# A GNN message-passing kernel: index rows broadcast by DMA to 128 partitions instead of by DMA to 4 and a shuffle

## The chip, the cores and the metric

One core of a Trainium2 chip runs the whole kernel. The metric is device microseconds of one execution; the profiled execution has a span (first to last instruction) and a time of its own, which is a little longer.

## The reference, cut to what matters

There are 50,000 nodes with 512 features and 12,500 edges (src, dst). For each edge, the rows of both its nodes are layer-normalised and cut at zero, joined to 1024 numbers, multiplied by a weight of 1024 x 512, and cut at zero again; the messages are summed at the src node and added to x.

```python
h = jnp.maximum(_layernorm(x), 0.0)
x_ij = jnp.concatenate([h[src], h[dst]], axis=1)          # 12500 x 1024
m_ij = jax.nn.relu(x_ij @ W.T + b)                        # 12500 x 512
out = x + jax.ops.segment_sum(m_ij, src, num_segments=50000)
```

The edges are sorted by dst, so equal src values may lie in any two tiles; within two neighbouring tiles they are summed on chip, and the rest by adds in memory.

## The kernel before, in words

The edges are cut into 98 tiles of 128 (TILES, the last one padded), one edge per partition. All engines run their own written-out order, coupled by semaphores; in each engine's loop a step s works on several tiles at once (s+2 down to s-3), and two neighbouring tiles form a pair.

SyncE loads the indices, the weights (four loads) and the bias, and then copies x to out in 125 pieces of 800 KB, memory to memory, never more than three in flight (line 168, COPY_AHEAD). GpSimd gathers the two rows of each edge (gather(t), line 186; 8 buffers, XS, so tile t waits until ACT has centred tile t-8), first for tiles 0 to 55 and then, from tile 56 on, interleaved with the adds: seven pairs of adds to eight gathers. add(pair), line 202, adds two tiles of summed messages to rows of out with an indirect DMA. The first add waits for all copies; each later pair waits until the pair before has landed. 13 pairs of adds are left after the last gather.

DVE takes statistics of tile s+2, adds the bias to the products of tile s-1 (add_bias, line 281, into zb), compares the sources of tile s-1 (same_source), computes the reciprocal deviation of tile s+2 (scales), the low parts of tile s+1 (ht_lo) and the low part of the message of tile s-1. ACT copies the transposed high parts (ht_hi), the high part of the message, the deviation, centres and divides tile s+2, and on odd steps copies two tiles of sums into a ring of 52 slots (store_sums). TensorE transposes tile s+1, makes 24 matmuls of 128 x 512 for tile s, and on even steps six matmuls that sum the messages of two tiles by source.

same_source needs, on every partition, the 256 source numbers of the pair as a row. In the kernel before, ACT loads them (load_row, line 382) to partitions 0, 32, 64 and 96 of one of four buffers (row_lanes, ROWS), and at the first tile of each pair DVE spreads them to all partitions with a stream shuffle into the one src_row (line 288). The comparison itself (line 297) writes `same`; line 299 counts earlier equal sources in `found`. ACT issues a load in its odd steps, behind store_sums and ahead of divide in the order of its program, for the pair of tile s+5.

Of the kernel before, what the change touches and what calls it, by code (L numbers as in the profile page):

```python
# [5 lines left out]
def gnn_message_passing_kernel(  # L6
# [9 lines left out]
    F32 = mybir.dt.float32  # L16
    F32R = mybir.dt.float32r
    I32 = mybir.dt.int32
    ALU = mybir.AluOpType
    ACT = mybir.ActivationFunctionType  # L20

    P = 128
    N, D = x.shape
# [9 lines left out]
    XS = 8  # L33
    RING = 52
    FIRST_ADD = 56
    ROWS = 4
    LANES = 32
    COPY_RUNS = 16
    COPY_ROWS = COPY_RUNS * 25
    COPIES = N // COPY_ROWS  # L40
# [6 lines left out]
    with ctx:  # L47
        def sb(name, shape, dt):
            return ctx.enter_context(nc.sbuf_tensor(name, shape, dt))
# [4 lines left out]
        def sem(name):  # L54
            return ctx.enter_context(nc.semaphore(name))
# [27 lines left out]
        h = sb("h", [P, 2, SIDES, D], F32)  # L83
        ht_hi = sb("ht_hi", [P, 2, SIDES, KD * P], F32R)
        ht_lo = sb("ht_lo", [P, 2, SIDES, KD * P], F32R)
        row_lanes = sb("row_lanes", [P, ROWS, 2 * P], I32)
        src_row = sb("src_row", [P, 2 * P], I32)


        same = sb("same", [P, 3, P], F32R)  # L90
        found = sb("found", [P, 2 * P], F32)
        count = sb("count", [P, 2], F32)
        move = sb("move", [P, 2], F32)
        zb = sb("zb", [P, OUT], F32)
        m_hi = sb("m_hi", [P, 2, OUT], F32R)
        m_lo = sb("m_lo", [P, 2, OUT], F32R)

# [13 lines left out]
        eps_made = sem("eps_made")  # L111
        spare_made = sem("spare_made")
        x_arrived = [sem(f"x_arrived{b}") for b in range(XS)]
        lanes_made = sem("lanes_made")
        row_arrived = [sem(f"row_arrived{b}") for b in range(ROWS)]
        row_spread = sem("row_spread")
        scattered = sem("scattered")
        src_cast = sem("src_cast")
        w_hi_ready = sem("w_hi_ready")
# [55 lines left out]

        @block.gpsimd
        def _(pool):

            def gather(t):
                b = t % XS  # L180
                if t >= XS:
                    pool.wait_ge(centred, SIDES * (t - XS + 1))
                for s, (nodes, loaded) in enumerate(((src_i, src_loaded), (dst_i, dst_loaded))):
                    if t == 0:
                        pool.wait_ge(loaded, 16)
                    nc.gpsimd.indirect_dma_start(  # L186
                        out=xg[:, b, s, :], out_offset=None, in_=x,
                        in_offset=bass.IndirectOffsetOnAxis(ap=nodes[:, t:t + 1], axis=0),
                        bounds_check=last_node, oob_is_err=False).then_inc(x_arrived[b], 16)

            def add(pair):

                if pair == 0:
                    pool.wait_ge(spare_filled, 16)
                    for j in range(COPY_SLOTS):
                        pool.wait_ge(copied[j], 16 * (COPIES // COPY_SLOTS))
                else:
                    pool.wait_ge(scattered, 32 * pair)
                pool.wait_ge(add_ready, 2 * pair + 2)
                for t in (2 * pair, 2 * pair + 1):  # L200
                    pool.wait_ge(ring_filled, t + 1)
                    nc.gpsimd.indirect_dma_start(  # L202
                        out=out, out_offset=bass.IndirectOffsetOnAxis(ap=add_i[:, t:t + 1], axis=0),
                        in_=ring[:, t % RING, :], in_offset=None, bounds_check=last_row,
                        compute_op=ALU.add).then_inc(scattered, 16)

            nc.gpsimd.memset(row_lanes[:, :, :], 0).then_inc(lanes_made, 1)
            last_node = pool.to_reg(N - 1)
            last_row = pool.to_reg(N + 2 * P - 1)
            nc.gpsimd.iota(spare_i[:, :], pattern=[[P, 2]], base=N, channel_multiplier=1).then_inc(spare_made, 1)  # L210
            nc.gpsimd.memset(eps[:, :], EPS).then_inc(eps_made, 1)
            nc.gpsimd.memset(identity[:, :], 0.0).then_inc(consts, 1)
            nc.gpsimd.memset(earlier[:, :], 1.0).then_inc(consts, 1)
            pool.wait_ge(consts, 2)
            nc.gpsimd.affine_select(out=identity[:, :], in_=identity[:, :], compare_op=ALU.not_equal, fill=1.0,
                                    base=0, pattern=[[-1, P]], channel_multiplier=1).then_inc(consts, 1)
            nc.gpsimd.affine_select(out=earlier[:, P:2 * P], in_=earlier[:, P:2 * P], compare_op=ALU.is_gt,
                                    fill=0.0, base=0, pattern=[[-1, P]], channel_multiplier=1
                                    ).then_inc(consts, 1)
            for t in range(FIRST_ADD):  # L220
                gather(t)

            added = 0
            for t in range(FIRST_ADD, TILES):
                while added < min((t - FIRST_ADD + 1) * 7 // 8, (t - 7) // 2):
                    add(added)
                    added += 1
                gather(t)
            for pair in range(added, PAIRS):
                add(pair)  # L230
            pool.wait_ge(scattered, 16 * TILES)

        @block.vector
        def _(dve):
# [41 lines left out]
            def add_bias(t, b):  # L276
                dve.wait_ge(mm_done, t + 1)
                if not isinstance(t, int):

                    dve.wait_ge(stats_done, SIDES * (t + 4))  # L280
                nc.vector.tensor_tensor(zb[:, :], z_ps[b][:, :], bias_bc[:, :], ALU.add).then_inc(biased, 1)  # L281

            def same_source(t, m):

                b = m % 2
                if b == 0:
                    dve.wait_ge(row_arrived[m // 2], 2 * (t - m) + 16)
                    nc.vector.stream_shuffle(src_row[:, :], row_lanes[:, m // 2, :], [0] * LANES
                                             ).then_inc(row_spread, 2)
                    dve.wait_ge(row_spread, t + 2)  # L290
                if not (isinstance(t, int) and t < 2):
                    dve.wait_ge(agg_done, t - 1)

                width = (b + 1) * P
                row = src_row[:, 0:width]
                mine = src_f[:, bass.ds(t, 1)]
                nc.vector.tensor_scalar(same[:, b:2 * b + 1, :].rearrange("p a j -> p (a j)"), row, mine, None,
                                        ALU.is_equal).then_inc(same_ready, 1)
                nc.vector.scalar_tensor_tensor(out=found[:, 0:width], in0=row, scalar=mine,  # L299
                                               in1=earlier[:, 2 * P - width:], op0=ALU.is_equal, op1=ALU.mult,  # L300
                                               accum_out=count[:, b:b + 1]).then_inc(counted, 1)
# [10 lines left out]

            def message_low(t, b):
                dve.wait_ge(mhi_ready, t + 1)
                nc.vector.scalar_tensor_tensor(out=m_lo[:, b, :], in0=zb[:, :], scalar=0.0,  # L315
                                               in1=m_hi[:, b, :].bitcast(F32), op0=ALU.max, op1=ALU.subtract
                                               ).then_inc(mlo_ready, 1)

# [60 lines left out]
        def _(act):  # L379
            def load_row(t, slot):  # L380

                act.dma_start(row_lanes[0::LANES, slot, :],
                              src_rows[0:1, bass.ds(t * P, 2 * P)].to_broadcast([P // LANES, 2 * P])
                              ).then_inc(row_arrived[slot], 16)

            def w_high_parts(first, end):
# [34 lines left out]
            def message_high(t, b):  # L421
                act.wait_ge(biased, t + 1)
                if not (isinstance(t, int) and t < 2):
                    act.wait_ge(agg_done, t - 1)
                nc.scalar.activation(m_hi[:, b, :], zb[:, :], ACT.Relu).then_inc(mhi_ready, 1)  # L425

            def store_sums(t, again):

# [8 lines left out]
            def step(s, m, again=False):  # L437

                b = m % 2

                def has(d):
                    return not isinstance(s, int) or 0 <= s + d < TILES
                if has(1):
                    high_parts(s + 1, 1 - b)
                if has(-1):
                    message_high(s - 1, 1 - b)
                if has(2):
                    deviation(s + 2, b)
                    centre(s + 2, (m + 2) % XS)
                if b and has(-3):  # L450
                    store_sums(s - 3, again)
                if b and has(-3) and has(2 * ROWS - 2):

                    act.wait_ge(counted, s - 1)
                    load_row(s + 2 * ROWS - 3, (m - 3) % XS // 2)
                if has(2):
                    divide(s + 2, b)

            act.wait_ge(lanes_made, 1)
            for pair in range(ROWS):  # L460
                load_row(2 * pair, pair)
            act.wait_ge(eps_made, 1)

            nc.scalar.activation(warm[:, :], eps[:, :], ACT.Sqrt)
# [121 lines left out]
```

## Time and profile before

| what | value |
|---|---|
| median of 3 runs | 763.07 us (762.69 to 763.6) |
| the profiled execution, its time | 763.6 us |
| the profiled execution, its span | 761.9 us |
| TensorE matmul busy | 709.6 us, 93% |
| DVE busy | 591.7 us, 78% |
| ACT busy | 469.3 us, 62% |
| GpSimd busy | 364.6 us, 48% |
| mean granted TensorE clock | 0.973 |
| DMA packets, bytes | 35750, 182.72 MB |
| row_lanes loads | 49, 4.0 KB each |

Busy time is what an engine worked, of the span. The clock is the granted share of TensorE's full speed. A DMA share is the mean busy share of the core's 16 DMA engines; a queue's share is the time of its packets over 16 engines' time. Queue 0 carries the gathers and adds of GpSimd, queue 1 the DMAs that SyncE issues, queue 10 those of ACT. "ACTq" and "SPq" stand for the issuing of a DMA by the sequencer of ACT or SyncE.

### The profile page before, as it was taken

Reading aid. Unit: us, or ns where it says so; the run is one execution under the profiler, and the core shown is the slowest. Engines: PE = TensorE matmul, PEld = TensorE weight load, DVE = VectorE, ACT = ScalarE, POOL = GpSimd, SP = SyncE. Lnnn points to the kernel's source line nnn. Section 1 sums busy time; section 2 is a strip of 40 time slices with the busy share of each in tenths; the row PEclk is TensorE's granted clock in tenths of the full one; section 3 lists DMA queues with packets and bytes.
Section 4 is the critical chain, followed back from the end, with each engine's and each line's share of the span. In section 5 each row is a group of like instructions: output and inputs, shape, how many; then the busy total and the mean of one; then the engine's idle time right before and its main releaser. Section 6 shows DMA issues by size and latency. Waiting matters only on the chain.

```text
span 761.9 us, 13354 instructions
## 1 busy us (share of the span) xinstructions
PE 709.6 (93%) x3430; PEld 582.9 (77%) x3430; DVE 591.7 (78%) x1972; ACT 469.3 (62%) x892; POOL 364.6 (48%) x305
## 2 busy tenths in 40 slices
PE   1899999999999999999999999999999999999920
PEld 1688888888888888888888888888888888888810
DVE  4788888888788788788788788788888788888510
ACT  4675765765765765765765765765765766666400
POOL 7722322322223223323077777777777777743433
PEclk9899999999999999999999999999999999999965
DMA  6999999999999999999868787878878777856564
GB/s 232 393 366 353 350 370 368 365 369 365 347 371 360 362 374 356 361 375 369 306 115 141 159 136 141 152 150 132 156 138 150 147 134 143 147 68 80 61 79 55
DMA packets 35750, 182.72 MB, mean 240 GB/s; under 512 B 7306, under 2 KB 7502, under 8 KB 33720
## 3 DMA queue, kind: packets, MB, share of 16 engines
q0 software_dynamic: 29792, 77.00, 49.3%
q1 hardware_dynamic: 5552, 105.39, 35.8%
q10 hardware_dynamic: 392, 0.20, 0.1%
q14 instruction: 12, 0.10, 0.0%
q8 instruction: 2, 0.03, 0.0%
HBM read 156.96 MB, written 128.61 MB: 375 GB/s over the span
## 4 chain that ended last, share of the span: by engine, by line
PE 83%; DMA 7%; issue 5%; POOL 3%; ACT 1%; DVE 0%; SPq 0%; POOLq 0%
PE z_ps L513 22%; PE z_ps L514 22%; PE z_ps L515 22%; PE ht_ps L497 10%; DMA out<-ring,add_i 6%; POOL out L202 2%; PE agg_ps L525 1%; PE agg_ps L531 1%; PE agg_ps L526 1%; PE agg_ps L527 1%; PE agg_ps L530 1%; PE agg_ps L528 1%; POOL xg L186 1%; DMA xg<-x,dst_i 1%; DMA src_i<-src_cols 0%
## 5 line engine op out<-in xcount | busy, mean ns | idle before, releaser
L513 PE MATMUL z_ps<-w_hi,ht_hi 128*128 128x512 f32 x784 | 319.8, 408 | 2.9 <-DVE ht_lo L273 2.9
L514 PE MATMUL z_ps<-w_lo,ht_hi 128*128 128x512 f32 x784 | 311.3, 397 | 0.0
L515 PE MATMUL z_ps<-w_hi,ht_lo 128*128 128x512 f32 x784 | 311.0, 397 | 0.0
L397 ACT CAST ht_hi<-ht_ps 128x512 fp32r<-128x512 f32 x196 | 105.5, 589 | 235.7 <-PE ht_ps L497 235.7
L202 POOL DMA_INDIRECT out<-ring,add_i x98 | 157.9, 1611 | 124.0 <-DMA out<-ring,add_i 84.7
L186 POOL DMA_INDIRECT xg<-x,src_i x98 | 103.5, 1057 | 235.2 <-ACT h L406 220.3
L515 PEld LDWEIGHTS z_ps<-w_hi,ht_lo 128*128 128x128 f32 x784 | 148.1, 189 | 36.0
L513 PEld LDWEIGHTS z_ps<-w_hi,ht_hi 128*128 128x128 f32 x784 | 148.4, 189 | 34.7 <-DVE ht_lo L273 3.3
L514 PEld LDWEIGHTS z_ps<-w_lo,ht_hi 128*128 128x128 f32 x784 | 148.6, 190 | 31.7
L240 DVE BATCH_NORM_STATS2 stats<-xg 128x6 f32<-128x512 f32 x196 | 125.6, 683 | 8.2 <-issue 3.8
L413 ACT ACTIVATE h<-h,rstd 128x512 f32<-128x512 f32 x196 | 131.5, 725 | 0.6 <-DVE rstd L267 0.5
L406 ACT ACTIVATE h<-xg,neg_mean 128x512 f32<-128x512 f32 x196 | 130.5, 719 | 0.0
L273 DVE TENSOR_TENSOR ht_lo<-ht_ps,ht_hi 128x512 fp32r<-128x512 f32 x196 | 126.2, 686 | 0.0
L497 PE MATMUL ht_ps<-identity,h 128*128 128x128 f32 x784 | 103.3, 276 | 15.6 <-ACT h L413 15.6
L186 POOL DMA_INDIRECT xg<-x,dst_i x98 | 101.0, 1030 | 29.9 <-issue 29.9
L497 PEld LDWEIGHTS ht_ps<-identity,h 128*128 128x128 f32 x784 | 92.9, 143 | 28.8 <-issue 12.9
L281 DVE TENSOR_TENSOR zb<-z_ps,bias_bc 128x512 f32<-128x512 f32 x98 | 67.8, 691 | 13.4 <-PE z_ps L515 10.3
L254 DVE RECIPROCAL rough<-std 128x2 f32<-128x2 f32 x98 | 16.2, 166 | 71.0 <-ACT std L418 70.9
L425 ACT ACTIVATE m_hi<-zb 128x512 fp32r<-128x512 f32 x98 | 63.2, 645 | 10.5 <-PE agg_ps L528 5.4
L315 DVE SCALAR_TENSOR_TENSOR m_lo<-zb,m_hi 128x512 fp32r<-128x512 f32 x98 | 67.0, 684 | 0.0
L434 ACT COPY ring<-agg_ps 128x512 f32 (+1 forms) x98 | 52.3, 590 | 3.1 <-PE agg_ps L528 2.9
L299 DVE SCALAR_TENSOR_TENSOR found<-src_row,src_f,earlier 128x128 f32<-128x128 int32 x98 | 40.3, 412 | 0.0
(43 smaller groups left out, 419.0 us busy)
## 6 DMA issues: line engine op xcount, KB each, us to landing
out<-x SPq DMA_DIRECT2D x125, 800.0 KB, 8.4
ring<-w_t SPq DMA_DIRECT2D x4, 512.0 KB, 6.8
xg<-x,src_i POOLq DMA_INDIRECT x98, 8.4
xg<-x,dst_i POOLq DMA_INDIRECT x98, 22.8
out<-ring,add_i POOLq DMA_INDIRECT x98
row_lanes<-src_rows ACTq DMA_DIRECT2D x49, 4.0 KB
out<-x SPq DMA_DIRECT2D x1, 512.0 KB, 13.6
bias_bc<-bias SPq DMA_DIRECT2D x1, 256.0 KB, 12.7
```

The costliest lines, as they stand in the source:

```text
L186: nc.gpsimd.indirect_dma_start(out=xg[:, b, s, :], out_offset=None, in_=x, in_offset=bass.IndirectOffsetOnAxis(ap=nodes[:, t:t + 1], axis= ...
L202: nc.gpsimd.indirect_dma_start(out=out, out_offset=bass.IndirectOffsetOnAxis(ap=add_i[:, t:t + 1], axis=0), in_=ring[:, t % RING, :], in_o ...
L240: nc.vector.bn_stats(stats[:, b, s, :], xg[:, m, s, :]).then_inc(stats_done, 1)
L273: nc.vector.tensor_tensor(ht_lo[:, b, s, :], ht_ps[b][s][:, :], ht_hi[:, b, s, :].bitcast(F32), ALU.subtract).then_inc(lo_ready, 1)
L281: nc.vector.tensor_tensor(zb[:, :], z_ps[b][:, :], bias_bc[:, :], ALU.add).then_inc(biased, 1)
L397: nc.scalar.copy(ht_hi[:, b, s, :], ht_ps[b][s][:, :]).then_inc(hi_ready, 1)
L406: nc.scalar.activation(h[:, b, s, :], xg[:, m, s, :], ACT.Relu, bias=neg_mean[:, b, s:s + 1]).then_inc(centred, 1)
L413: nc.scalar.activation(h[:, b, s, :], h[:, b, s, :], ACT.Copy, scale=rstd[:, b, s:s + 1]).then_inc(h_ready, 1)
L497: last = nc.tensor.transpose(ht_ps[b][s][:, k * P:(k + 1) * P], h[:, b, s, k * P:(k + 1) * P], identity[:, :])
L513: nc.tensor.matmul(z_ps[b][:, :], hi, w_hi[:, c, :], start=(c == 0), stop=False)
L514: nc.tensor.matmul(z_ps[b][:, :], hi, w_lo[:, c, :], start=False, stop=False)
L515: last = nc.tensor.matmul(z_ps[b][:, :], lo, w_hi[:, c, :], start=False, stop=(c == K - 1))
```

## The change

row_lanes, its memset on GpSimd, its semaphore and the shuffle go. src_row has two buffers, one per pair, and ACT loads each with a DMA that writes the 256 numbers to all 128 partitions. Two loads stand ahead of the loop instead of four, and in step s the load is for the pair of tile s+1 instead of s+5. DVE waits for the load's semaphore at each tile, and reads the buffer directly. zb has two buffers. GpSimd's two register loads (last_node, last_row) move ahead of its other work.

```diff
-    ROWS = 4
-    LANES = 32
...
-        row_lanes = sb("row_lanes", [P, ROWS, 2 * P], I32)
-        src_row = sb("src_row", [P, 2 * P], I32)
+        src_row = sb("src_row", [P, 2, 2 * P], I32)
...
-        zb = sb("zb", [P, OUT], F32)
+        zb = sb("zb", [P, 2, OUT], F32)
...
-            nc.gpsimd.memset(row_lanes[:, :, :], 0).then_inc(lanes_made, 1)
...
-                nc.vector.tensor_tensor(zb[:, :], z_ps[b][:, :], bias_bc[:, :], ALU.add).then_inc(biased, 1)
+                nc.vector.tensor_tensor(zb[:, b, :], z_ps[b][:, :], bias_bc[:, :], ALU.add).then_inc(biased, 1)
...
-                b = m % 2
-                if b == 0:
-                    dve.wait_ge(row_arrived[m // 2], 2 * (t - m) + 16)
-                    nc.vector.stream_shuffle(src_row[:, :], row_lanes[:, m // 2, :], [0] * LANES
-                                             ).then_inc(row_spread, 2)
-                    dve.wait_ge(row_spread, t + 2)
+                b, row_slot = m % 2, m // 2 % 2
+
+                dve.wait_ge(row_arrived[row_slot], 4 * (t - m) + 16 * (m // 4) + 16)
...
-                row = src_row[:, 0:width]
+                row = src_row[:, row_slot, 0:width]
...
-                act.dma_start(row_lanes[0::LANES, slot, :],
-                              src_rows[0:1, bass.ds(t * P, 2 * P)].to_broadcast([P // LANES, 2 * P])
+                act.dma_start(src_row[:, slot, :],
+                              src_rows[0:1, bass.ds(t * P, 2 * P)].to_broadcast([P, 2 * P])
                               ).then_inc(row_arrived[slot], 16)
...
-                if b and has(-3) and has(2 * ROWS - 2):
+                if b and has(-2) and has(2):
 
                     act.wait_ge(counted, s - 1)
-                    load_row(s + 2 * ROWS - 3, (m - 3) % XS // 2)
+                    load_row(s + 1, (m + 1) // 2 % 2)
...
-            act.wait_ge(lanes_made, 1)
-            for pair in range(ROWS):
-                load_row(2 * pair, pair)
+            load_row(0, 0)
+            load_row(2, 1)
```

## Rows read from the trace of the kernel before

**Rows 1.** The page's chain that ended last, by engine, share of the span.

```profile
PE 83%; DMA 7%; issue 5%; POOL 3%; ACT 1%; DVE 0%; SPq 0%; POOLq 0%
```

**Rows 2.** Three windows: start:end, length, busy per engine; clock, DMA share, GB/s.

```profile
60.00:160.00 100.00, 100.00 (x490) 82.28 (x490) 82.61 (x279) 66.05 (x126) 28.41 (x28) 1.00 1.00 365
400.00:650.00 250.00, 250.00 (x1224) 205.79 (x1223) 209.65 (x696) 163.49 (x312) 183.33 (x139) 1.00 0.79 144
660.00:760.00 100.00, 68.14 (x321) 55.07 (x319) 50.00 (x167) 38.50 (x73) 40.94 (x27) 0.84 0.57 73
```

**Rows 3.** Timeline near the end: start, duration, engine, line, work, idle before.

```profile
650.27 1.33 ACT L406 ACTIVATE h<-xg,neg_mean 128x512 f32<-128x512 f32 x2
657.62 1.09 POOL L186 DMA_INDIRECT xg<-x,src_i  x1 [0.30 <-ACT h L406]
661.34 1.62 POOL L202 DMA_INDIRECT out<-ring,add_i  x1 [1.29 <-DMA out<-ring,add_i]
751.04 1.56 POOL L202 DMA_INDIRECT out<-ring,add_i  x1 [3.91 <-DMA out<-ring,add_i]
```

**Rows 4.** Timeline around the first add.

```profile
374.35 0.52 SPq L168 DMA_DIRECT2D out<-x  x1
...
357.34 1.00 POOL L186 DMA_INDIRECT xg<-x,src_i  x1 [4.15 <-ACT h L406]
...
382.35 1.63 POOL L202 DMA_INDIRECT out<-ring,add_i  x1 [22.69 <-issue]
...
386.16 1.09 POOL L186 DMA_INDIRECT xg<-x,src_i  x1 [0.31 <-issue]
```

**Rows 5.** The view of line 168: who waited for it, us, times.

```profile
  POOL out L202: 22.7, 1
```

**Rows 6.** DMA queues and issues, window 60 to 370 us.

```profile
DMA packets 10996, 112.76 MB, mean 364 GB/s; under 512 B 3292, under 2 KB 3380, under 8 KB 9263
...
q1 hardware_dynamic: 3457, 88.53, 73.6%
q0 software_dynamic: 7359, 24.10, 26.4%
...
out<-x SPq DMA_DIRECT2D x108, 800.0 KB, 8.4
```

**Rows 7.** DMA queues, window 67.5 to 69.2 us: packets, MB, share of 16 engines.

```profile
q10 hardware_dynamic: 8, 0.00, 0.9%
```

**Rows 8.** Timeline: the loop's first two row loads.

```profile
47.81 0.58 ACTq L382 DMA_DIRECT2D row_lanes<-src_rows  x1
...
62.02 0.52 ACTq L382 DMA_DIRECT2D row_lanes<-src_rows  x1
```

**Rows 9.** Timeline of ACT, DVE and TensorE, 205 to 220 us.

```profile
205.45 0.52 ACTq L382 DMA_DIRECT2D row_lanes<-src_rows  x1
206.07 0.17 DVE L254 RECIPROCAL rough<-std 128x2 f32<-128x2 f32 x1 [1.28 <-ACT std L418]
208.10 1.36 ACT L413 ACTIVATE h<-h,rstd 128x512 f32<-128x512 f32 x2
210.09 1.03 PE L497 MATMUL ht_ps<-identity,h 128*128 128x128 f32 x8
218.43 0.44 DVE L288 STREAM_SHUFFLE src_row<-row_lanes 128x256 int32<-128x256 int32 x1
219.12 0.29 DVE L297 TENSOR_SCALAR same<-src_row,src_f 128x128 fp32r<-128x128 int32 x1 [0.25 <-DVE src_row L288]
```

**Rows 10.** Timeline of GpSimd: the first gather.

```profile
3.97 1.21 POOL L186 DMA_INDIRECT xg<-x,src_i  x1 [0.90 <-DMA src_i<-src_cols]
```

**Rows 11.** Gathers' time to land, 60 to 100 and 400 to 650 us; statistics 57.

```profile
DMA to landing us min/median/max: 23.6/31.0/49.9
...
DMA to landing us min/median/max: 3.7/4.4/4.7
...
416.26 1.28 DVE L240 BATCH_NORM_STATS2 stats<-xg 128x6 f32<-128x512 f32 x2
```

More of the change, by code:

```diff
@@ L113, in gnn_message_passing_kernel @@
         x_arrived = [sem(f"x_arrived{b}") for b in range(XS)]
-        lanes_made = sem("lanes_made")
-        row_arrived = [sem(f"row_arrived{b}") for b in range(ROWS)]
-        row_spread = sem("row_spread")
+        row_arrived = [sem(f"row_arrived{b}") for b in range(2)]
         scattered = sem("scattered")
@@ L177, in _ @@
         def _(pool):
+            last_node = pool.to_reg(N - 1)
+            last_row = pool.to_reg(N + 2 * P - 1)
             def gather(t):
@@ L205, in add @@
                         compute_op=ALU.add).then_inc(scattered, 16)
-            nc.gpsimd.memset(row_lanes[:, :, :], 0).then_inc(lanes_made, 1)
-            last_node = pool.to_reg(N - 1)
-            last_row = pool.to_reg(N + 2 * P - 1)
             nc.gpsimd.iota(spare_i[:, :], pattern=[[P, 2]], base=N, channel_multiplier=1).then_inc(spare_made, 1)
@@ L314, in message_low @@
                 dve.wait_ge(mhi_ready, t + 1)
-                nc.vector.scalar_tensor_tensor(out=m_lo[:, b, :], in0=zb[:, :], scalar=0.0,
+                nc.vector.scalar_tensor_tensor(out=m_lo[:, b, :], in0=zb[:, b, :], scalar=0.0,
                                                in1=m_hi[:, b, :].bitcast(F32), op0=ALU.max, op1=ALU.subtract
@@ L424, in message_high @@
                     act.wait_ge(agg_done, t - 1)
-                nc.scalar.activation(m_hi[:, b, :], zb[:, :], ACT.Relu).then_inc(mhi_ready, 1)
+                nc.scalar.activation(m_hi[:, b, :], zb[:, b, :], ACT.Relu).then_inc(mhi_ready, 1)
             def store_sums(t, again):
```

## The prediction, made before the changed kernel ran

> **What bounds the kernel now.** I read the chain of waits first, then a table of windows. It gives TensorE 83% [rows 1], and TensorE is busy without a gap in both of the windows that I show, 60 to 160 and 400 to 650 us [rows 2], so the first reading is "bound by matmuls". The end contradicts it: GpSimd issues the last pair of adds at 751.04 us [rows 3]. So I read GpSimd's timeline. One idle stretch stands out, 22.69 us ahead of the first add, put down to "issue" [rows 4]. The view of line 168 names who was waited for: the copy of x to out [rows 5]. The last of the 125 copies is issued at 374.35 us and the first add starts at 382.35 us, 8.0 us later [rows 4], which is a copy's time to land (median 8.4 us) [rows 6]. From there GpSimd is one chain. Each pair of adds waits until the pair before has landed: 36 pairs from 382.35 to 661.34 us take 7.75 us each, and the 12 steps from 661.34 to 751.04 us take 7.48 us each [rows 3, 4]. Does the chain ever wait for TensorE's side? The last gather, of tile 97, may start when ACT has centred tile 89, at 650.27 + 1.33 = 651.6 us; it starts at 657.62 us [rows 3]. It is 6.0 us late on its own account; the 0.30 us put down to ACT is the ordinary gap between two issues. So the end is the landing of the last copy plus about 379.5 us of add chain (761.9 - 382.35), and TensorE has 6 us of slack.
>
> What sets the landing of the last copy? From 60 to 370 us the 16 DMA engines are full (73.6% and 26.4% of their time by two queues) and move 112.76 MB at 364 GB/s [rows 6]. In that stretch whatever is added to the DMA engines pushes the copies back.
>
> **What the change removes.** 49 shuffles of 0.44 us on DVE, with the gap behind them 0.69 us per pair of tiles (218.43 to 219.12 us, where the comparison starts) [rows 9]. DVE still waits 1.28 us for ACT's deviation in the next operations [rows 9], and TensorE has no gap: gain 0. The memset of row_lanes on GpSimd: the first gather then waits 0.90 us more for src_i [rows 10], so an earlier finish buys nothing. The second zb buffer removes a conflict that the order on DVE already excluded: message_low(t), the last reader of zb, precedes add_bias(t+1) on the same engine. Gain 0.
>
> **What it adds, in the copy phase.** Each row load goes from 4 partitions x 1 KB to 128 x 1 KB, 131 KB instead of 4 KB; on each engine 8 packets of 1 KB and one for the semaphore. The price in engine time, from three rows. The stretch as a whole: 131,072 B / 364 GB/s = 0.36 us of all 16 engines [rows 6]. The copies' own queue: 73.6% of 16 x 310 us is 3651 us for 88.53 MB, 41 ns per KB, so 0.34 us per load [rows 6]. The old row load: 0.9% of 16 x 1.7 us is 0.245 us for its 4.1 KB, 60 ns per KB, so 0.49 us [rows 7]; but that one pays a semaphore packet with every KB, the new one with every eighth. I take 0.38 us, near the bulk rate, and keep 0.34 and 0.49 as ends.
>
> How many? The change moves no issue in time: the issue stands at the same point of ACT's step, for tile s+1 instead of s+5. In the loop they come every 14.33 us from 47.81 us on [rows 8, 9]: 23 by 374 us and a 24th at 377 us, while the late copies still run. 24 x 0.38 = 9.1 us, less 0.4 us for the old loads (24 x 0.015 us): **8.7 us**, between 7.8 and 11.4. No gather takes part in the extension, as the 57th is issued at 357.34 us and the next waits behind the first add [rows 4]. The two loads ahead of the loop run while the first gathers and weights come in, beside src_i, on which the first gather waits [rows 10]: 2 x 0.38 = 0.76 us at most, 0 at least, and I take **0.4 us**; a gain is excluded, as src_i is asked for no earlier.
>
> The Trainium skill (DMA: Bandwidth & Descriptors, "Anatomy of one DMA") prices the data part of a DMA at its bytes over 436 GB/s, which would be 0.30 us a load and 6.8 us in place of 8.7; the stretch shows 364 GB/s with full engines [rows 6], so the rows decide.
>
> **What it adds, in the add phase.** 23 loads remain. The engines have a share of 0.79 there, and 0.57 once the gathers have ended [rows 2]. A load costs time only when it stands in front of an add that GpSimd waits for. With only adds left, the engines work 0.57 x 7.48 = 4.3 us of each step, so about half of the loads meet one: 23 x 0.38 x 0.5 = **4 us**, with bounds of 0 (all fall beside) and 8.7 (all in front).
>
> **The new wait.** The row is now loaded one pair ahead instead of four. A load issued at 205.45 us is needed by DVE where the shuffle stands now, at 218.43 us, 13.0 us later [rows 9]. Behind DVE's wait stand same, the count, rstd for ACT's divide, and ht_lo for the next products. Cover before TensorE notices: 0.69 us of the shuffle's slot; 1.28 us of DVE's wait for the deviation (reciprocal at 206.07 us); about 1 us that rstd is ahead of the divide at 208.10 us (five short operations from 206.07 us); and 1.3 us between the first half of the divide (208.8) and its transposes at 210.09 us [rows 9]. So TensorE waits once a load takes over 13.0 + 4.3 = 17.3 us. How long does it take? The small load issued at 62.02 us has its 8 packets between 67.5 and 69.2 us [rows 7, 8]: 5.5 us to the first and 1.7 us between engines. Nine packets on one engine need turns. The gather queue got 7359/16 packets in 310 us, one per 0.67 us [rows 6]; with as many turns, nine take 6 us, and the load lands after 5.5 + 6 + 1.7 = 13 us. I take no cost, with DVE waiting a little and TensorE not. Gathers: the slowest of 60 to 100 us landed after 49.9 us, with a lead of about 57 us (eight tiles of 7.17 us) [rows 11]. If the new queue's turns push them beyond that, TensorE lags by some us and has 6 + 13 us of cover (below). Gather 57 moves from 386.16 to some 395 us, lands after 4.4 us, and is wanted at 416.26 us [rows 4, 11].
>
> **Sum.** 0.4 + 8.7 + 4 = 13.1 us. Profiled execution: span 761.9 + 13.1 = 775.0 us, and its time 763.6 + 13.1 = 776.7. That execution is 0.5 us above the median of 763.07, so I predict **776 us**, 1.7% slower. The terms' ends (7.8 to 20.9) give 771 to 784.
>
> **Rivals.** (B) *The wait takes over.* If the load's queue gets only as many turns as the copies' queue (3457/16 packets, one per 1.43 us [rows 6]), nine take 12.9 us and the load lands after 20 us: 2.8 us of TensorE stall per pair, some 20 pairs in the copy phase, 56 us of lag, less the 6 us of cover: 813 us. It decides from a lag of 6 + 13 = 19 us in all, some 0.9 us per pair. For it: gathers of nearly the same shape take up to 49.9 us [rows 11]. Against: those stand behind other gathers in their own queue, the row loads behind none. The Trainium skill (same page, "Queues, rings and completion order") has each engine go round its queues and drain a whole packet of some 9 to 17 descriptors before it switches. By that all nine would go in one turn and the load would land after some 8 us, with no stall; no row here shows nine descriptors of this queue together. Chance 0.15.
> (C) *The loads cost the copies nothing.* A packet's time may contain waiting on memory rather than on the engine, and a row read 128 times is a small read; then the loads fill gaps and the copies land as now, at 382 us. The time would be 763 to 767 us, the cost of the add phase alone, so not slower where that is nought. For it: the page's share counts a packet's whole duration. Against: the two queues' shares add up to 100.0% over 310 us [rows 6]. It decides where the last copy lands before 384 us. Chance 0.13.
> (D) Faster, by a start or an end that no row shows: 0.04. The forecast has the other 0.68.
>
> Less than 0.2% (1.5 us) can't be told from no change. Slower: the forecast, B, and 0.05 of C, 0.88; same 0.08; faster 0.04. The range 767 to 790 leaves out most of B and the low part of C, 0.2 in all.
>
> **What would show it.** The first add near 391.5 us, with GpSimd's wait before it grown from 22.7 to some 32 us; a DMA share still 1.00 before it; queue 10 near 144 packets per load and 0.38 us per load and engine; add steps on average 0.08 us longer; DVE's waits for the row below 2 us; TensorE without gaps. The forecast is wrong if the first add stays at 382 us, if TensorE shows gaps that add up to over 19 us, or if the add steps grow by over 0.2 us each.

## The result: 4.9% slower, and the profile after

The changed kernel takes 795.4 to 821.4 us in four timed runs (median 808.8), the kernel before 763.2 us. Executions differ in state, so the ratio of 1.049 (95% interval 1.037 to 1.062) compares the faster ones, 795.4 and 806.3 us, with 763.2 us, and the profiled execution, a slower one of 808.76 us with a span of 807.0 us, serves for order and places. The forecast was 776 us, the range 767 to 790. Repeated on another chip the ratio was 1.048 (1.042 to 1.055).

GpSimd first, as in [rows 3, 4]. From the timeline of the changed kernel, GpSimd and ACT (start, duration, engine, line, work, idle before):

```profile
408.52 1.01 POOL L183 DMA_INDIRECT xg<-x,src_i  x1 [4.14 <-ACT h L397]
...
411.15 1.63 POOL L199 DMA_INDIRECT out<-ring,add_i  x1 [0.30 <-issue]
...
701.45 1.33 ACT L397 ACTIVATE h<-xg,neg_mean 128x512 f32<-128x512 f32 x2
...
703.06 1.09 POOL L183 DMA_INDIRECT xg<-x,src_i  x1 [1.75 <-ACT h L397]
...
796.25 1.56 POOL L199 DMA_INDIRECT out<-ring,add_i  x1 [4.09 <-DMA out<-ring,add_i]
```

Ahead of the first add the idle time is 0.30 us, where it was 22.69 us: the copies no longer set its start. The gather of tile 56 does, which waits for ACT's tile 48; it is issued at 408.52 us instead of 357.34, a lag of 51.2 us. The last gather has its wait back too: 1.75 us for ACT, which centres tile 89 at 701.45 instead of 650.27 us, again 51.2 us later. The gather itself is 45.4 us later (703.06 against 657.62), and the span 45.1 us longer. So the loss of this execution is a lag of TensorE's side of 51.2 us, less the 6 us of slack that [rows 3] showed.

That is not the only way to the same loss. In the profiled execution of the repetition (span 799.2 us), the first add and the last gather are:

```profile
411.86 1.63 POOL L199 DMA_INDIRECT out<-ring,add_i  x1 [27.04 <-issue]
...
693.89 1.09 POOL L183 DMA_INDIRECT xg<-x,src_i  x1 [0.30 <-issue]
```

Here GpSimd waits 27.04 us for the copies, the first add starts 29.5 us later than the 382.35 us of [rows 4] (on a chip where the kernel before takes 769.1 us, so some of it is the chip's), and the last gather waits for nothing. TensorE's side lags too (the gather of tile 56 starts at 382.32 us, 25.0 us late), but that lag does not reach the end. So in the first execution the gathers set the end, and in the repetition the copies do.

Where does the lag of the first execution arise? Windows of the changed kernel (columns as in [rows 2]), and below them two windows of the kernel before:

```profile
12.00:60.00 48.00, 32.79 (x135) 26.70 (x136) 28.95 (x94) 26.24 (x50) 22.99 (x23) 0.86 1.02 374
60.00:160.00 100.00, 94.64 (x448) 75.83 (x447) 69.87 (x232) 60.69 (x112) 26.11 (x26) 0.98 1.00 356
160.00:260.00 100.00, 84.69 (x382) 68.45 (x381) 65.09 (x215) 52.54 (x98) 22.27 (x22) 0.93 0.97 350
260.00:370.00 110.00, 103.84 (x490) 83.12 (x489) 79.77 (x266) 67.94 (x127) 29.18 (x28) 0.98 0.98 351
410.00:650.00 240.00, 240.00 (x1176) 197.38 (x1175) 195.87 (x635) 157.93 (x301) 166.27 (x126) 1.00 0.77 147
...
220.00:225.00 5.00, 5.00 (x16) 4.14 (x15) 4.64 (x17) 4.45 (x8) 1.07 (x2) 0.50 0.96 306
```

```profile
12.00:60.00 48.00, 41.49 (x179) 33.95 (x180) 36.74 (x115) 30.23 (x57) 24.66 (x25) 0.93 1.02 378
60.00:370.00 310.00, 310.00 (x1518) 255.25 (x1518) 257.10 (x867) 204.93 (x392) 85.36 (x84) 1.00 1.00 364
```

TensorE, full before (the second fence), now has 26.8 us of gaps between 60 and 370 us, and is full again once the copies have gone (from 410 us on). Its granted clock falls too, to 0.93 from 160 to 260 us; in the one stretch shown, 220 to 225 us, it is busy throughout at 0.50, which is 1.2 instead of 2.4 GHz, after it had worked 2.09 us of the five before. What each is worth can be estimated from the counts of matmuls. TensorE does 1518 in 310 us before, 4.90 per us; the changed kernel does 198 fewer between 60 and 370 us, 40.4 us of work, of which the gaps are 26.8 us and the lower clock the other 13.6 us. The 44 fewer between 12 and 60 us are 9.0 us more. That makes 49.4 of the 51.2 us, all ahead of the end of the copies.

What did it wait for? From the waits of the changed kernel, 30 to 395 us (engine, line, whom it waited for; us, times, longest):

```profile
DVE same L288 <- DMA src_row<-src_rows: 43.5, 11, 6.3
DVE stats L234 <- DMA xg<-x,dst_i: 29.3, 7, 6.4
PE ht_ps L487 <- ACT h L404: 27.0, 10, 10.4
```

Two kinds of DMA are late: the rows (43.5 us) and the gathers (29.3 us). One late row, issue and use:

```profile
260.28 0.34 ACTq L373 DMA_DIRECT2D src_row<-src_rows  x1
...
279.53 0.39 DVE L288 TENSOR_SCALAR same<-src_row,src_f 128x128 fp32r<-128x128 int32 x1 [3.54 <-DMA src_row<-src_rows]
```

It came after 19.2 us. And the DMA queues of 60 to 370 us, beside [rows 6]:

```profile
DMA packets 12223, 109.26 MB, mean 352 GB/s; under 512 B 3224, under 2 KB 5656, under 8 KB 10524
...
q1 hardware_dynamic: 3396, 86.79, 73.2%
q0 software_dynamic: 6088, 19.94, 21.0%
q10 hardware_dynamic: 2735, 2.49, 4.1%
```

In this execution the copies' queue gave up almost nothing (88.53 to 86.79 MB, 73.6 to 73.2%), and the gathers' queue fell from 24.10 to 19.94 MB, from 26.4 to 21.0%. In the repetition it was the copies that gave up more:

```profile
q1 hardware_dynamic: 3213, 82.34, 70.2%
q0 software_dynamic: 6768, 22.17, 24.7%
q10 hardware_dynamic: 2888, 2.63, 4.6%
```

Part of the gathers' fall is an effect of the lag and not its cause, as a gather is issued only once ACT has centred the tile eight before. The rows took, in the first execution, 4.1% of 4960 us = 203 us for 2735/144 = 19 loads, which is 0.67 us per load and engine, not 0.38.

### The profile page after: what moved, and what is told of

It reads as the page before. It is cut to its first block, busy times and chain, and to the rows that moved or that the text cites. A ratio compares the mean times of both kernels' runs of the same rounds, so it can differ in the third digit from the quotient of the medians.

```text
span 807.0 us, 13243 instructions
## 1 busy us (share of the span) xinstructions
PE 724.0 (90%) x3430; PEld 588.0 (73%) x3430; DVE 572.9 (71%) x1874; ACT 475.8 (59%) x892; POOL 364.6 (45%) x304
## 4 chain that ended last, share of the span: by engine, by line
DMA 37%; PE 22%; issue 12%; POOL 12%; DVE 8%; another core or an unknown queue 5%; ACT 3%; ACTq 0%; DVEq 0%; SPq 0%; POOLq 0%
DMA out<-ring,add_i 21%; DMA src_row<-src_rows 14%; POOL out L199 9%; PE z_ps L503 5%; PE z_ps L504 5%; PE z_ps L505 5%; PE ht_ps L487 3%; POOL xg L183 3%; DVE ht_lo L267 1%; DMA ring<-w_t 1%; DVE stats L234 1%; DVE m_lo L306 1%; DVE zb L275 1%; ACT h L397 1%
## 5 line engine op out<-in xcount | busy, mean ns | idle before, releaser
L487 PE MATMUL ht_ps<-identity,h 128*128 128x128 f32 x784 | 109.4, 284 | 41.9 <-ACT h L404 41.8
L487 PEld LDWEIGHTS ht_ps<-identity,h 128*128 128x128 f32 x784 | 95.6, 147 | 59.7 <-ACT h L404 32.6
L288 DVE TENSOR_SCALAR same<-src_row,src_f 128x128 fp32r<-128x128 int32 x98 | 32.6, 332 | 48.1 <-DMA src_row<-src_rows 43.5
```

Source lines behind the costliest of these rows:

```text
L487: last = nc.tensor.transpose(ht_ps[b][s][:, k * P:(k + 1) * P], h[:, b, s, k * P:(k + 1) * P], identity[:, :])
```

## The experiments

Not every chip gives the kernel before the same time (medians of 762.5 to 770.3 us in these runs), so times are compared as ratios to the kernel before on the same chip. Places in a trace shift too: small_lead1, as fast as the kernel before on its chip, has its first add at 387.08 us and not at 382.35, so some 5 us between first adds of different chips mean nothing. extra_act, extra_sp, p64_lead4 and before_copy4 ran where the kernel before takes 762.5 us, as in the first measurement.

**Size and lead apart.** The first theory was rival B in pure form: the row is late because its lead is one pair. Four kernels, on one chip.

Wide loads, old lead, shuffle kept (wide_lead4):

```diff
-                act.dma_start(row_lanes[0::LANES, slot, :],
-                              src_rows[0:1, bass.ds(t * P, 2 * P)].to_broadcast([P // LANES, 2 * P])
+                act.dma_start(row_lanes[:, slot, :],
+                              src_rows[0:1, bass.ds(t * P, 2 * P)].to_broadcast([128, 2 * P])
```

> The kernel before with its four buffers, its shuffle and its lead of four pairs, but each row load goes to all 128 partitions (131 KB instead of 4 KB). Late-row theory: TensorE's lag in the changed kernel comes from a load that takes 13 to 19 us to land while it is wanted after 13 us; with four pairs of lead (56 us) no row is late, DVE waits 0 us for a row, and only the DMA time is left: the first add near 391 us, 772 to 784 us in all. Crowding theory: the loads' extra packets hold back the gathers, whatever the lead; then DVE waits 20 us or more for gathers and the time is 790 to 820 us. Free-load theory: 763 to 767 us.

Small loads, lead of one pair (small_lead1):

```diff
-                if b and has(-3) and has(2 * ROWS - 2):
+                if b and has(-3) and has(2):
...
-                    load_row(s + 2 * ROWS - 3, (m - 3) % XS // 2)
+                    load_row(s + 1, (m + 1) % XS // 2)
...
-            for pair in range(ROWS):
+            for pair in range(2):
```

> The kernel before with its small loads to 4 partitions and its shuffle, but two loads ahead of the loop and a lead of one pair, as in the changed kernel. Late-row theory: the small load has landed 7 us after its issue, under the 13 us; 763 us, within 0.2% of before. If a lead of one pair is too short for any load: over 775 us, with waits of DVE for the row.

Both edits together (wide_lead1):

> The kernel before with both: 128 partitions and a lead of one pair, the shuffle kept. Late-row theory: as the changed kernel, 795 to 825 us, with some 10 waits of DVE for the row in the copy phase; the shuffle's 0.69 us per pair makes it up to 15 us slower than the changed kernel, as DVE is on the path once it waits. Crowding theory: as wide_lead4 within its scatter. If the removed shuffle or the second zb buffer caused the loss: 772 to 784 us.

The changed kernel with four buffers and the old lead, zb single again (direct_lead4):

```diff
-        src_row = sb("src_row", [P, 2, 2 * P], I32)
+        src_row = sb("src_row", [P, 4, 2 * P], I32)
...
-                if b and has(-2) and has(2):
+                if b and has(-3) and has(6):
...
-                    load_row(s + 1, (m + 1) // 2 % 2)
+                    load_row(s + 5, (m - 3) % XS // 2)
```

> The changed kernel with four row buffers and a lead of four pairs; zb has one buffer again, to make room. No shuffle. Late-row theory: 772 to 784 us, equal to wide_lead4 within 5 us, apart from the start, where four wide loads now stand beside the index load. Crowding theory: 790 to 820 us.

| kernel | row load | lead | ratio to before (95%) |
|---|---|---|---|
| small_lead1 | 4 partitions | 1 pair | 1.000 (0.998 to 1.002) |
| wide_lead4 | 128 | 4 pairs | 1.037 (1.029 to 1.045) |
| wide_lead1 | 128 | 1 pair | 1.033 (1.030 to 1.035) |
| direct_lead4 | 128, no shuffle | 4 pairs | 1.041 (1.035 to 1.046) |

The late-row theory fell. The short lead costs nothing with small loads, and the long lead saves nothing with wide ones. So the size of the load makes the loss, and the lead decides which transfer comes late. A rest stays open: wide_lead1 loses 3.3% (3.0 to 3.5), the changed kernel on another chip 4.8% (4.2 to 5.5), and these intervals do not overlap. Between the two lie the shuffle, the second zb buffer and the two loads at the start; no run tests them one by one beside the copies. In wide_lead4 no row is late, but (waits of 30 to 400 us, and the DMA view of 60 to 370 us):

```profile
DVE stats L240 <- DMA xg<-x,dst_i: 71.7, 24, 7.3
...
q10 hardware_dynamic: 2709, 2.47, 5.0%
...
row_lanes<-src_rows ACTq DMA_DIRECT2D x19, 128.0 KB, 17.0
...
xg<-x,dst_i POOLq DMA_INDIRECT x37, 61.3
```

the gathers of the dst rows land 61.3 us after their issue (median), later than their lead of 57 us, and DVE waits 71.7 us for them. In wide_lead1 the rows take the waits (58.4 us in 19) and the gathers are hardly late (4.6 us in 2), probably because a DVE that is held back asks for them more slowly. The shuffle, kept in wide_lead1, did not make it slower than the changed kernel, against what I had expected of it.

wide_lead1 and small_lead1 differ in nothing but the width of the load and ran on one chip, so they price the sum's two large terms. Their first adds, wide_lead1 and then small_lead1:

```profile
402.96 1.63 POOL L202 DMA_INDIRECT out<-ring,add_i  x1 [11.29 <-issue]
```

```profile
387.08 1.63 POOL L202 DMA_INDIRECT out<-ring,add_i  x1 [28.79 <-DVE add_i L310]
```

In both the last gather waits for nothing, so the end is the first add plus the chain. (The second line names DVE, whose work was long done.) The first add comes 15.9 us later. From there to the end it takes 388.6 instead of 380.2 us (spans 791.6 and 767.3), 8.4 us more.

**Bytes or packets.** The same bytes in twice and in half the packets, and fewer bytes.

double_packets, wide_lead4 with each load in two:

```diff
+                for a in range(2):
+                    act.dma_start(row_lanes[:, slot, a * P:(a + 1) * P],
+                                  src_rows[0:1, bass.ds(t * P + a * P, P)].to_broadcast([P, P])
+                                  ).then_inc(row_arrived[slot], 16)
```

> As the run with 128 partitions and a lead of four pairs (there 3.7% slower than before), but each row load is issued as two loads of 128 x 512 B: the same bytes in twice the packets. Turn theory: the DMA engines serve the queues packet by packet in turn, so each row packet takes a turn from the gathers; twice the packets hold the gathers back about twice as long, 815 us or more (over 6% slower). Byte theory: only the bytes count; 3 to 4.5% slower as with whole packets.

half_packets, one load of 128 x 2 KB per two pairs:

```diff
+                act.dma_start(row_lanes[:, 2 * half:2 * half + n // 2, :].rearrange("p a j -> p (a j)"),
+                              src_rows[0:1, bass.ds(t * P, n * P)].to_broadcast([P, n * P])
+                              ).then_inc(row_arrived[half], 16)
...
-                if b and has(-3) and has(2 * ROWS - 2):
+                if m % 4 == 1 and has(-5) and has(3):
```

> As the run with 128 partitions and a lead of four pairs, but one load brings the rows of two pairs (128 x 2 KB): the same bytes in half the packets; lead two pairs or more. Turn theory: half the turns, 1.5 to 2.5% slower than before. Byte theory: 3 to 4.5% slower.

p32_lead4 and p64_lead4, wide_lead4 with 32 and 64 partitions:

```diff
-                act.dma_start(row_lanes[0::LANES, slot, :],
+                act.dma_start(row_lanes[0::4, slot, :],
```

> The kernel before, its lead and its shuffle, with each row load to 32 partitions (33 KB, two packets per engine) instead of 4. Both theories: a quarter of the wide load's cost if it is proportional, 0.9% slower; if the loss begins only when the gathers' reserve of some 7 us (57 us of lead, 49.9 us the slowest landing) is used up, no gather is late and it is within 0.5% of before.

> The kernel before with each row load to 64 partitions (66 KB, four packets per engine), lead of four pairs. In proportion to the bytes, between 0.5% at 32 partitions and 3.7% at 128: 1.2 to 1.8% slower, and the gathers in the copy phase not late. If the loss sets in with the end of the gathers' reserve: under 1.2% with no gather late, or over 2% with DVE waiting for gathers.

| kernel | KB per pair | packets per engine and pair | ratio (95%) | dst gathers land after | first add |
|---|---|---|---|---|---|
| p32_lead4 | 33 | 2 | 1.005 (1.003 to 1.007) | 40.9 us | 390.20 us |
| p64_lead4 | 66 | 4 | 1.009 (1.006 to 1.012) | 51.5 us | 383.61 us |
| half_packets | 131 | 4 | 1.025 (1.023 to 1.027) | 49.8 us | 396.98 us |
| wide_lead4 | 131 | 8 | 1.037 (1.029 to 1.045) | 61.3 us | 404.47 us |
| double_packets | 131 | 16 | 1.037 (1.033 to 1.041) | 36.0 us | 409.00 us |

Half the packets cost less, so bytes are not all of it (half_packets also has another lead, two pairs or more, and an issue only every other pair). Twice the packets cost the same, so turns in proportion to packets are not it either: the turn theory had asked for over 6%. And the loss in double_packets has another form: no gather is late, TensorE is full, and the copies pay. Its window, and the POOL timeline at the first add:

```profile
60.00:370.00 310.00, 310.00 (x1519) 254.96 (x1518) 256.29 (x867) 204.67 (x391) 85.31 (x84) 1.00 0.98 351
```

```profile
357.58 1.00 POOL L186 DMA_INDIRECT xg<-x,src_i  x1 [4.15 <-ACT h L407]
409.00 1.63 POOL L202 DMA_INDIRECT out<-ring,add_i  x1 [49.10 <-ACT ring L435]
```

The gather of tile 56 is on time (357.58 us; 357.34 in [rows 4]), and the first add waits 49.10 us. (The view names ACT, whose work was long done; the last copy was issued near 400 us.) p64_lead4 is the test of the slack in small: its gather of tile 56 is issued at 371.77 instead of 357.34 us, a lag of 14.4 us; less the slack of 6 us that is 761.9 + 8.4 = 770.3 us, and its span is 770.5 us. I had expected under 1.2% only with no gather late; DVE waited 34.9 us for gathers, and it was 0.9%. The same sum for wide_lead4, whose last gather also waits for ACT, gives a lag of 44.5 us and 800.4 us, against a span of 801.0 us.

**Which queue pays.** The same wide load into a buffer that nothing reads, in a kernel with small row loads at a lead of one pair: on ACT's queue (extra_act) or on SyncE's, behind every fifth copy (extra_sp):

```diff
+                    if not again:
+                        act.wait_ge(extra_in[(m + 1) // 2 % 2], 4 * (s - m) + 16 * ((m + 1) // 4))
+                        load_extra(s + 1, (m + 1) // 2 % 2)
```

> The kernel before with small row loads (two buffers, lead of one pair, which cost nothing by themselves) and, until ACT's step 53, one further load per pair of 128 x 1 KB on ACT's queue into a buffer that nothing reads. No compute waits for these bytes. Queue theory: a third busy queue takes its turns from the gathers; DVE waits 20 us or more for gathers, 2.5 to 4% slower. Engine-time theory: only the engines' time counts and the copies end later; no gaps, 1.5 to 2.5% slower, equal to the next run.

```diff
+                if j == 0:
+                    if not (isinstance(n, int) and n == 0):
+                        sp.wait_ge(extra_in, 16 * n)
+                    sp.dma_start(extra[:, :],
+                                 src_rows[0:1, bass.ds(n * P, 2 * P)].to_broadcast([P, 2 * P])
+                                 ).then_inc(extra_in, 16)
```

> The same further load of 128 x 1 KB into a buffer that nothing reads, 25 of them in the copy phase, but issued by SyncE behind every fifth copy, in the copies' own queue. Queue theory: no new queue, so the gathers keep their turns, no wait of DVE for gathers; only the copies end later, by 25 x 0.4 to 0.7 us = 10 to 17 us, 1.2 to 2.2% slower and clearly faster than the run on ACT's queue. Engine-time theory: as the run on ACT's queue.

extra_act: 1.039 (1.030 to 1.047), with DVE waiting 43.5 us for gathers. No computation reads these bytes, so the traffic alone makes a loss of this size. But the gathers did not set the end of its profiled execution, the fastest of its four. Its first add:

```profile
401.41 1.63 POOL L204 DMA_INDIRECT out<-ring,add_i  x1 [20.13 <-issue]
```

It waits 20.13 us for copies and comes 19.1 us later than in [rows 4]; the last gather waits for nothing, and the span (781.0 us) is 19.1 us longer. So traffic on ACT's queue holds back both the gathers and the copies, and the end follows whichever is later.

extra_sp: 1.044 (1.040 to 1.048). Half of the queue theory held, half fell: in the copies' own queue the loads leave the gathers alone (they even land after 16.9 us, median of the dst rows), but the kernel is not faster than extra_act, and the copies end far later than the 10 to 17 us that I gave. The waits, the window and the first add of extra_sp:

```profile
DVE stats L249 <- DMA xg<-x,dst_i: 1.1, 1, 1.1
```

```profile
60.00:370.00 310.00, 310.00 (x1515) 255.06 (x1514) 258.07 (x867) 205.12 (x391) 85.36 (x84) 1.00 0.97 346
```

```profile
411.24 1.63 POOL L211 DMA_INDIRECT out<-ring,add_i  x1 [55.08 <-issue]
```

411.24 - 382.35 = 28.9 us for 25 loads, 1.16 us each, where their bytes at 364 GB/s would take 0.36 us. The DMA share is 0.97 instead of 1.00, so the engines stand idle for some 9 us of the 310, and the mean rate is 346 GB/s instead of 364.

**The copies in flight.** after_copy2 and before_copy4 change one number:

```diff
-    COPY_AHEAD = 3
+    COPY_AHEAD = 2
```

> The changed kernel with two copies in flight instead of three. If the copies' queue keeps its turns and the gathers and row loads share the rest, fewer copies in flight give both of them more: DVE's waits for rows and gathers in the copy phase fall from 76 us to under 20 us, TensorE's gaps nearly vanish, and the copies end later (first add after 411 us is then set by the copies). If the small packets wait on memory and not on turns, the waits stay above 50 us.

> The kernel before with four copies in flight instead of three, nothing else. If the copies' queue has idle turns at three, the copies now take more: the first add starts earlier than 382 us, and the gathers land later than 50 us; as long as TensorE's lag stays under 6 us it is up to 1% faster, beyond that slower. If the copies' queue is never empty at three, nothing changes (within 0.3%).

after_copy2: 1.104 (1.099 to 1.109), with DVE waiting for no row and no gather; before_copy4: 1.162 (1.155 to 1.168), with 163.0 us of waits for gathers. The DMA views of 60 to 370 us, after_copy2:

```profile
src_row<-src_rows ACTq DMA_DIRECT2D x22, 128.0 KB, 7.0
xg<-x,dst_i POOLq DMA_INDIRECT x42, 7.7
```

and before_copy4:

```profile
q1 hardware_dynamic: 3518, 89.71, 78.6%
q0 software_dynamic: 4840, 15.84, 17.7%
...
xg<-x,dst_i POOLq DMA_INDIRECT x24, 97.0
```

The more copies are in flight, the later everything else lands: a wide row load after 7.0 us with two, after 17 us with three; a dst gather after 36.2 us with three and 97.0 us with four in the kernel before. Both neighbours of three are worse where they were run: with two, the changed kernel's engines are no longer full (share 0.93) and its first add comes at 462.31 us; with four, the gathers of the kernel before starve. My hope of up to 1% for four in flight was wrong by far.

**The rest of the sum.** Without the 125 copies and the adds' wait for them, so that out holds only the sums:

```diff
-            for j in range(COPY_SLOTS):
-                copy(0, j)
-            with sp.Fori(1, rounds) as n:
-                for j in range(COPY_SLOTS):
-                    copy(n, j)
...
-                    for j in range(COPY_SLOTS):
-                        pool.wait_ge(copied[j], 16 * (COPIES // COPY_SLOTS))
```

> The kernel before without its 125 copies of x to out and without the adds' wait for them (so out holds only the sums). Reference for the next run. The first add then follows the gather of tile 56 near 360 us, and the end is the add chain or TensorE: 738 to 745 us.

> The changed kernel without the 125 copies and the adds' wait for them. If the whole loss comes from the copy phase, this run and the one before it agree within 5 us, and what is left is the start and the row loads among the adds (forecast 0.4 and 4 us). If the removed shuffle, the second zb buffer or the short lead cost something by themselves, it is over 10 us slower.

754.4 us for the kernel before (I had given 738 to 745: the adds start 24 us earlier, but TensorE's side then sets much of the end) and 759.3 us for the changed one. The 5.0 us between them is all that the change costs where the DMA engines have room. The start moves, but it does not account for them. The first gather of before_nocopy, then of after_nocopy:

```profile
3.73 1.21 POOL L181 DMA_INDIRECT xg<-x,src_i  x1 [0.66 <-DMA src_i<-src_cols]
```

```profile
5.94 1.21 POOL L178 DMA_INDIRECT xg<-x,src_i  x1 [3.66 <-DMA src_i<-src_cols]
```

Two loads of 131 KB stand beside the index load, and the first gather is 2.2 us later. But the gather of tile 56 starts at 355.55 and 355.66 us, and the last one at 649.93 and 650.04 us, so 0.1 us of the 2.2 is left. The last pair of adds is issued 2.2 us later in after_nocopy, so nearly all of the difference in span (752.7 and 755.0 us) arises in the 12 add steps behind the last gather. after_start lets ACT wait for the indices first:

```diff
+            act.wait_ge(src_loaded, 16)
             load_row(0, 0)
```

> The changed kernel, with ACT waiting for the source indices before it issues its first two row loads. In the changed kernel the first gather starts 2.6 us later than before, because the index load stands beside 262 KB of rows. With the wait the first gather is back near 4 us. Start theory: that gives back 2.6 us of time. If the gathers in the copy phase decide, the time is unchanged within its scatter of some 2%.

> The changed kernel once more, beside the others on this chip. By its first measurement 4.9% slower than before (3.7 to 6.2%); a chip on which DMA is slower would show it in both kernels.

The first gather is back at 3.46 us, and the time is not: 1.055 (1.047 to 1.063) against 1.048 (1.042 to 1.055) for the changed kernel on the same chip. The two intervals overlap, so no gain or loss of the edit can be told.

## Why the prediction was wrong, by its own steps

- **What bounds the kernel** held. The end is the first add plus the chain of adds, or TensorE's side once it lags by more than its slack. The first execution went the second way (51.2 - 6.0 = 45.2 us against 45.1 us measured, and p64_lead4 within 0.2 us), the repetition, wide_lead1 and extra_act the first.
- **8.7 us for the loads in the copy phase**, by way of "whatever is added to the DMA engines pushes the copies back", is the step that failed. The term took a load to cost its own engine time and nothing else, and only the copies to pay. Its size is wrong: the first add came 15.9 us later with wide loads than with small ones (wide_lead1 against small_lead1), 19.1 us in extra_act and 28.9 us in extra_sp. Even as engine time it was too low: 0.67 us of each engine per load in the changed kernel, 0.82 us in wide_lead4 (5.0% of 4960 us for 18.8 loads) and 0.52 us with no copies at all (after_nocopy, 3.7% of 4960 us for 22 loads), against the 0.38 us that I took and the 0.49 us of my upper end. And at these prices 24 loads come to 16 to 20 us, less than the delay in extra_sp, so there the added loads also slowed the copies beside them; by what, no run shows.
- **The same step left out a second payer.** In the first execution the last copy was issued at 382.45 us, 8.1 us later than before, much as forecast, and no add waited for it. The end was set by the gathers, and no term of the sum had them. They have a price of their own, as each tile's gathers feed TensorE for 7.17 us: once their reserve is gone, TensorE waits.
- **The gathers' reserve**: I had read a slowest landing of 49.9 us against a lead of 57 us and called the lag "some us". With four pairs of lead for the rows, this is the margin that gave way (wide_lead4, direct_lead4, p64_lead4).
- **The new wait** was priced at nothing because I had the load land after 13 us. It landed after 17.1 us (median, the changed kernel's repetition), and 19.2 us in the case above. The limit that I had worked out, 17.3 us, lies right among these, so DVE's waits of 43.5 us reached TensorE in part. I had named the doubt about turns and then let the friendlier count stand. The Trainium skill (DMA: Bandwidth & Descriptors, "Queues, rings and completion order") would have the nine descriptors go in one turn, and the load would then land after some 8 us by my estimate. It took 7.0 us with two copies in flight and 17 us with three, so the time with three speaks against it; no view here shows the turns themselves.
- **Rival B** gave 813 us, and 808.8 us was the median of the timed runs, but its mechanism is only half of it. That the row is waited for is seen, in the repetition in 19 pairs and for 59.7 us in all. But TensorE's lag there was 25.0 us and not 56, the copies set the end, and a longer lead does not cure the loss (wide_lead4, direct_lead4). That its time is so near is luck.
- **Add phase**: 4 us forecast, with 8.7 as its upper bound; 8.4 us measured where the adds set the end (wide_lead1 against small_lead1). Whether more of the loads met an add or each cost more than 0.38 us is not separated.
- **Start**: 0.4 us forecast. The first gather was 2.2 us later without copies, and 0.1 us of that was left at tile 56.
- **Removed work**, gain 0: after_nocopy, without the shuffle and with TensorE full, is no faster than before_nocopy.

It stays open which queue pays in a given kernel. The same bytes as 512 B packets left the gathers on time and slowed only the copies; as 1 KB packets they slowed both, and which of the two set the end differed even between two executions of the changed kernel. I have no rule for that.

## What to carry to other kernels

When the DMA engines are full, the bytes of an added transfer are only the lower end of its price. Ask for every other queue what waits for it, and how much reserve lies between its slowest landing and its lead (here 49.9 of 57 us), and work out the end for each of them. A broadcast DMA that saves 0.44 us of an engine with time to spare is a bad trade at 131 KB, even when nothing waits for it. And if a longer lead is to cure a late transfer, check whether the next one in line then comes late.

## What the runs showed of the hardware that I had not expected

- The time to land depends far more on what is in flight than on size: the same 131 KB load took 3.2 us without copies (after_nocopy), 7.0 us beside two copies of 800 KB in flight and 17 us beside three; dst gathers took 7.7 us in after_copy2, 36.2 us in the kernel before, and 97.0 us with four copies in flight.
- A load of 128 x 1 KB costs more than its bytes: by its packets' time 0.52 us of each engine without copies, 0.67 to 0.82 us when the engines are full, and 1.16 us of delay per load in the copies' own queue, against 0.36 us at the mean rate. The same per pair was 0.59 us in 2 KB packets (half_packets, 3.8% of 4960 us for 10 loads of two pairs).
- A small fall of the DMA share, from 1.00 to 0.97 or 0.98 between 60 and 370 us, went with a loss of 4% (extra_sp, double_packets). Idle engines are only part of it, some 9 us of 28.9 in extra_sp. That few copies are in flight and each is done only when its slowest engine is, would explain the empty engines; no run tests it.
